# An attention and recurrence layer: bias folded into the input weights, the attended tile scaled on ScalarE, and the recurrent state written once in fp32

## What was changed

The bias products go. The tokens are shifted by 1 (`TOKEN_SHIFT`), and each column of U gets its mean taken out and the bias divided by 256 added: a normalised token sums to zero, so a token shifted by 1 times such a column gives the old product plus the bias. The means come from fp32 products in the setup (`input_means`). The scaled U is made once by VectorE in PSUM, and ScalarE takes its high part from there. ScalarE, no longer VectorE, scales the projected tile and takes its relu, a slot later (`attended_scaled`). The state is written once, in fp32, and its upper two bytes are read in place as bfloat16 with a stride of two elements.

```diff
+    TOKEN_SHIFT = 1.0
-    WHEN = {..., 'project': 4, 'attended': 4, ...}
+    WHEN = {..., 'project': 4, 'row_sums': 4, 'attended': 5, ...}
-    GATE_INPUTS = ((-1, 0, 14), (0, 14, 28), (1, 28, 42))
+    GATE_INPUTS = ((-1, 0, 12), (0, 12, 24), (1, 24, 36))
...
+        h_now_top = h_now[:, :, :].bitcast(b16)[:, :, 1::2]
+        h_all_top = h_all[:, :, :, :].bitcast(b16)[:, :, :, 1::2]
...
+            def centre_inputs():
+                dve.wait_ge(means_ready, 1)
+                first_two = U_raw[:, :, 0:2, :].rearrange("p k g n -> p k (g n)")
+                V.tensor_tensor(first_two, z_step[0][:, :].unsqueeze(1).broadcast_to((P, KC, 2 * C)), first_two, ALU.add)
+                V.tensor_tensor(U_raw[:, :, 2, :], z_step[1][:, 0:C].unsqueeze(1).broadcast_to((P, KC, C)), U_raw[:, :, 2, :], ALU.add)
+                for g, half in enumerate(halves):
+                    last = V.tensor_scalar(bias_raw[:, g, :], bias_raw[:, g, :], half * Z / C / TOKEN_SHIFT, None, ALU.mult)
+                link(last)
...
-            def scale_bias():
-            def split_bias():
+            def scaled_U(g):
+                dve.wait_ge(low_parts_done, g + 2)
+                bias = bias_raw[:, g, :].unsqueeze(1).broadcast_to((P, KC, C))
+                V.scalar_tensor_tensor(scaled_part(3 + g), U_raw[:, :, g, :], U_by[:, g:g + 1], bias, ALU.mult, ALU.add).then_inc(U_scaled, 1)
...
-            def attended_scaled(a):
+            def row_sums(a):
                 dve.wait_ge(projected, a + 1)
-                V.reciprocal(rsum[:, :], misc[:, 0:1]).then_inc(tail_chain, 1)
-                dve.wait_ge(tail_chain, 2 * a + 1)
-                V.tensor_scalar(misc[:, 1:C + 1], misc[:, 1:C + 1], rsum[:, :], 0.0, ALU.mult, ALU.max).then_inc(tail_chain, 1)
+                V.reciprocal(rsum[:, :], misc[:, 0:1]).then_inc(rsum_ready, 1)
             def attended_added(a):
-                dve.wait_ge(tail_chain, 2 * a + 2)
-                V.tensor_tensor(x_all[:, a, :], misc[:, 1:C + 1], x_all[:, a, :], ALU.add).then_inc(t_ready, 1)
+                dve.wait_ge(attended, a + 1)
+                V.tensor_tensor(x_all[:, a, :], attn[:, :], x_all[:, a, :], ALU.add).then_inc(t_ready, 1)
...
             def high_half(k, sig, count, two_h):
                 dve.wait_ge(sig.c_act, count)
-                V.scalar_tensor_tensor(h_hi[:, k, :], t_o[:, k, :], 1.0, t_c[:, k, :], ALU.add, ALU.mult).then_inc(sig.h_hi_ready, 1)
-                V.scalar_tensor_tensor(two_h[:, k, :], t_o[:, k, :], 1.0, t_c[:, k, :], ALU.add, ALU.mult).then_inc(sig.h_ready, 1)
+                V.scalar_tensor_tensor(two_h[:, k, :], t_o[:, k, :], 1.0, t_c[:, k, :], ALU.add, ALU.mult).then_inc(sig.h_hi_ready, 1)
-            def low_half(k, sig, count, two_h):
-                dve.wait_ge(sig.h_ready, count)
-                V.tensor_tensor(h_lo[:, k, :], two_h[:, k, :], h_hi[:, k, :], ALU.subtract).then_inc(sig.h_lo_ready, 1)
+            def low_half(k, sig, count, two_h, top):
+                dve.wait_ge(sig.h_hi_ready, count + 1)
+                V.tensor_tensor(h_lo[:, k, :], two_h[:, k, :], top[:, k, :], ALU.subtract).then_inc(sig.h_lo_ready, 1)
...
             def kept_hidden(n):
-                V.scalar_tensor_tensor(h_hi[:, :, dst], t_o[:, :, src], 1.0, z_tanh(n)[:, :, src], ALU.add, ALU.mult).then_inc(first.h_hi_ready, 1)
-                V.scalar_tensor_tensor(z_hidden(n), t_o[:, :, :], 1.0, z_tanh(n), ALU.add, ALU.mult).then_inc(first.h_ready, 1)
+                V.scalar_tensor_tensor(state_of(n)[:, :, dst], t_o[:, :, src], 1.0, z_tanh(n)[:, :, src], ALU.add, ALU.mult).then_inc(first.h_hi_ready, 1)
...
             def high_U(g):
-                A.activation(U_hi[:, :, g * C:(g + 1) * C], U_raw[:, :, g, :], ACT.Copy, scale=U_by[:, g:g + 1])
-                A.activation(scaled_part(3 + g), U_raw[:, :, g, :], ACT.Copy, scale=U_by[:, g:g + 1]).then_inc(U_high, 1)
+                act.wait_ge(U_scaled, g + 1)
+                A.activation(U_hi[:, :, g * C:(g + 1) * C], scaled_part(3 + g), ACT.Copy).then_inc(U_high, 1)
...
+            def attended_scaled(a):                      # on ScalarE
+                act.wait_ge(rsum_ready, a + 1)
+                wait(act, t_ready, a)
+                A.activation(attn[:, :], misc[:, 1:C + 1], ACT.Relu, scale=rsum[:, :]).then_inc(attended, 1)
...
             def project_out(a):
-                misc_free(t_ready, a + 1)
+                misc_free(attended, a + 1)
...
-            PRODUCTS = 1 + 3 * KC
+            PRODUCTS = 3 * KC
             def input_products(m, col, which, halved=False):
-                    if n == 0:
-                        a, b = bias_parts[:, w], ones2[:, :]
...
             def state_high(n):
-                        kept_part(n, j, V_lo, c, h_hi)
-                        kept_part(n, j, V_hi, c, h_hi)
+                        kept_part(n, j, V_lo, c, state_top(n - 1))
+                        kept_part(n, j, V_hi, c, state_top(n - 1))
...
+            def input_means():
+                pe.wait_ge(l_loaded, 16 * 9)
+                pe.wait_ge(ident_ready, 4)
+                for gates, area in ((slice(0, 2), z_step[0][:, 0:2 * C]), (slice(2, 3), z_step[1][:, 0:C])):
+                    for c in range(KC):
+                        last = E.matmul(area, mean_of[:, :], U_raw[:, c, gates, :].rearrange("p g n -> p (g n)"),
+                                        start=c == 0, stop=c == KC - 1)
+                last.then_inc(means_ready, 1)
```

More of the change, by code:

```diff
@@ L58, in metaformer_layer @@
     HIGH_V_AT, HIGH_U_AT = ((0, 1), (0, 4), (0, 6)), ((1, 1), (1, 2), (1, 3))
+    TOKEN_SHIFT = 1.0
     LEAD = 4
-    WHEN = {'copy_mix': 2, 'turn_mix': 3, 'copy_turned': 4, 'project': 4, 'attended': 4, 'stats': 6, 'roots': 7, 'norm': 9, 'turn_tokens': 10, 'high': 11, 'low': 10, 'turn_max': 6, 'row': 6, 'added': 5, 'root': 7, 'shifted': 7}
+    WHEN = {'copy_mix': 2, 'turn_mix': 3, 'copy_turned': 4, 'project': 4, 'row_sums': 4, 'attended': 5, 'stats': 6, 'roots': 7, 'norm': 9, 'turn_tokens': 10, 'high': 11, 'low': 10, 'turn_max': 6, 'row': 6, 'added': 5, 'root': 7, 'shifted': 7}
     STEP = {'state': 2, 'gates': 3, 'cell': 3, 'tanh': 5, 'hidden': 5, 'cell_sum': 4, 'hidden_lo': 5, 'state_lo': 2, 'state_o': 2}
-    GATE_INPUTS = ((-1, 0, 14), (0, 14, 28), (1, 28, 42))
+    GATE_INPUTS = ((-1, 0, 12), (0, 12, 24), (1, 24, 36))
     x_halves = x.rearrange("b h w c -> (b h w) c").rearrange("(g t j) c -> j g t c", j=PER, t=TILES)
@@ L89, in metaformer_layer @@
         U_hi, U_lo = sb("U_hi", [P, KC, 3 * C], h16), sb("U_lo", [P, KC, 3 * C], h16)
[L90 to L93, removed]
+        bias_raw = sb("bias_raw", [P, 3, C])
+        mean_of = sb("mean_of", [P, P])
         W_raw = sb("W_raw", [P, KC, 3, D])
@@ L104, in metaformer_layer @@
         bn_seen = sb("bn_seen", [P, 1])
-        peaks, l_peaks = sb("peaks", [P, 6]), sb("l_peaks", [P, 4])
+        peaks, l_peaks = sb("peaks", [P, 6]), sb("l_peaks", [P, 3])
         top_col, top_row = sb("top_col", [6, 1]), sb("top_row", [6, P])
@@ L110, in metaformer_layer @@
             sb("W_by", [P, 1]), sb("W_back", [P, 1]), sb("qkv_by", [P, 3]), sb("proj_by", [P, 3]), sb("score_by", [P, 1]))
-        span, inv_r, r_pow = sb("span", [P, 2]), sb("inv_r", [P, 2]), sb("r_pow", [P, 2])
+        span, inv_r = sb("span", [P, 1]), sb("inv_r", [P, 1])
         U_by = sb("U_by", [P, 3])
-        b_by, var_by, ones_by = (sb(name, [P, 1]) for name in ("b_by", "var_by", "ones_by"))
+        var_by = sb("var_by", [P, 1])
         x_all = sb("x_all", [P, TILES, C])
@@ L133, in metaformer_layer @@
         rsum = sb("rsum", [P, 1])
+        attn = sb("attn", [P, C])
         l_n = sb("l_n", [P, C])
@@ L143, in metaformer_layer @@
         h_all = sb("h_all", [P, KC, L, SEGS])
+        h_now = sb("h_now", [P, KC, SEGS])
+        h_now_top = h_now[:, :, :].bitcast(b16)[:, :, 1::2]
+        h_all_top = h_all[:, :, :, :].bitcast(b16)[:, :, :, 1::2]
         warm_h, warm_c = sb("warm_h", [P, KC, SEGS]), sb("warm_c", [P, KC, SEGS])
@@ L154, in metaformer_layer @@
         V_high, U_high, low_parts_done, edge_rows = sem("V_high"), sem("U_high"), sem("low_parts_done"), sem("edge_rows")
+        means_ready, U_scaled = sem("means_ready"), sem("U_scaled")
         x_loaded = [sem(f"x_loaded{g}") for g in range(GROUPS)]
@@ L164, in metaformer_layer @@
             sem("peak_scored"), sem("peak_read"), sem("max_ready"), sem("max_turned"), sem("max_rows"), sem("m_chain"))
-        scored, exp_done, low_done, mixed_chunk, mix_copied, mix_turned, mix_ready, projected, tail_chain, t_ready = (
+        scored, exp_done, low_done, mixed_chunk, mix_copied, mix_turned, mix_ready, projected, rsum_ready, attended, t_ready = (
             sem("scored"), sem("exp_done"), sem("low_done"), sem("mixed_chunk"), sem("mix_copied"), sem("mix_turned"), sem("mix_ready"), sem("projected"),
-            sem("tail_chain"), sem("t_ready"))
+            sem("rsum_ready"), sem("attended"), sem("t_ready"))
```

(127 more changed lines are left out.)

16 lines of the change are left out of this document (3 added, 13 removed).

## The computation

```python
x = x + conv(ln(x))                     # conv: attention of one head over 64*64 tokens
#   q, k, v = relu(x @ Wq + bq), relu(x @ Wk + bk), relu(x @ Wv + bv)    # 256 -> 32
#   conv = relu(softmax(q @ k.T) @ v @ Wo + bo)                          # 32 -> 256
t = x as 4096 tokens of 256 channels
t = t + ffn(ln(t))                      # ffn: a recurrence over the tokens
def step(h, c, x_t):
    i = sigmoid(x_t @ U_i + b_i + h @ V_i)
    g = tanh(x_t @ U_c + b_c + h @ V_c)
    o = sigmoid(x_t @ U_o + b_o + h @ V_o)
    c = h * c + i * g
    h = o * tanh(c)
    return h, c, h
# ln: (v - mean) / sqrt(var + eps) over the 256 channels, no learned factors
```

## The kernel as it stood

| | before |
|---|---|
| time, median of 3 runs | 597.01 us (593.53 to 649.33) |
| the profiled execution, its own time | 595.53 us |
| its span, slowest core | 593.6 us |
| TensorE busy / loading weights | 521.8 us (88%) / 459.1 us (77%) |
| VectorE busy | 485.7 us (82%) |
| ScalarE busy | 345.2 us (58%) |
| GpSimd busy | 333.8 us (56%) |
| granted TensorE clock, mean of the cores | 0.970 to 0.978 |

### Profiler output for the unedited kernel

How to read it: one execution, slowest core, us unless ns; L and a number is a source line. 1 busy time by engine, 2 the same in 40 slices (tenths; PEclk the granted TensorE clock), 3 DMA queues, 4 the chain that set the end, 5 groups by cost and what they waited for, 6 DMA issues and landing times.

```text
span 593.6 us, 27703 instructions; the slowest of 8 cores (589.8 to 593.6 us)
## 1 busy us (share of the span) xinstructions
PE 521.8 (88%) x11543; PEld 459.1 (77%) x11543; DVE 485.7 (82%) x1834; ACT 345.2 (58%) x879; POOL 333.8 (56%) x404
## 2 busy tenths in 40 slices
PE   0498667889999999999999999999998999999993
PEld 0365345778888888888888888888887999999993
DVE  1887598888888888888888888899876788888885
ACT  0589456656666666666666666666664344444442
POOL 7255456977877887787778778877883000000000
PEclk9999877999999999999999999999999999999997
DMA  6920000000000000000000000000000121111111
GB/s 120 223 74 2 2 1 1 2 4 4 2 4 3 3 4 3 3 3 4 4 4 2 4 4 2 4 4 2 4 4 3 41 56 33 33 30 30 31 30 29
DMA packets 12817, 12.15 MB, mean 20 GB/s; under 512 B 2705, under 2 KB 12690, under 8 KB 12690
## 3 DMA queue, kind: packets, MB, share of 16 engines
q1 hardware_dynamic: 12258, 10.33, 7.7%
q10 hardware_dynamic: 432, 0.02, 0.0%
HBM read 6.15 MB, written 4.19 MB: 17 GB/s over the span
## 4 chain that ended last, share of the span: by engine, by line
PE 61%; DVE 25%; ACT 4%; issue 4%; POOL 1%; DVEq 0%; POOLq 0%; ACTq 0%
DVE chunk_max L546 12%; PE bank L1199 10%; PE bank L1192 10%; PE bank L1124 7%; PE bank L1111 7%; PE bank L1216 6%; PE bank L1270 6%; PE bank L1135 3%; PE bank L1292 3%; DVE bank L633 2%; PE bank L1143 2%; PE bank L1054 2%; DVE x_all L637 2%; PE bank L1117 2%; PE bank L1164 1%
## 5 line engine op out<-in xcount | busy, mean ns | idle before, releaser
L376 POOL TENSOR_TENSOR probs_lo<-probs 128x512 f16<-128x512 f32 x256 | 259.9, 1041 | 75.9 <-ACT probs L928 75.8
L546 DVE TENSOR_REDUCE chunk_max<-bank 128x1 f32<-128x512 f32 x256 | 175.6, 688 | 34.1 <-PE bank L1111 33.9
L928 ACT ACTIVATE probs<-bank 128x512 f32<-128x512 f32 x256 | 148.5, 594 | 24.6 <-PE bank L1124 23.5
L1111 PE MATMUL bank<-keys,queries 128*128 128x512 f16 x256 | 100.3, 393 | 4.7 <-POOL queries L325 3.1
L1124 PE MATMUL bank<-queries,keys 128*128 128x128 f16 x1024 | 100.8, 222 | 1.4 <-ACT queries L922 1.4
L1216 PE MATMUL bank<-l_hi,U_lo 128*128 128x64 f16 x696 | 84.3, 193 | 0.0
L1216 PE MATMUL bank<-l_hi,U_hi 128*128 128x64 f16 x696 | 84.2, 193 | 0.0
L1216 PE MATMUL bank<-l_lo,U_hi 128*128 128x64 f16 x696 | 84.2, 193 | 0.0
L1216 PEld LDWEIGHTS bank<-l_hi,U_hi 128*128 128x128 f16 x696 | 64.4, 98 | 19.9
L1135 PE MATMUL bank<-vals,probs 128*128 128x66 f16 x1024 | 75.2, 196 | 1.5 <-ACT mix_q L932 1.5
L1124 PEld LDWEIGHTS bank<-queries,keys 128*128 128x128 f16 x1024 | 64.6, 99 | 3.5 <-ACT queries L922 2.2
(11 more groups left out here) (216 smaller groups left out, 1554.8 us busy)
## 6 DMA issues: line engine op xcount, KB each, us to landing
x_all<-in_x_dram SPq DMA_DIRECT2D x16, 256.0 KB, 9.3
out_dram<-y_out SPq DMA_DIRECT2D x64, 64.0 KB, 2.1
V_raw<-in_L_ffn_V_i_dram SPq DMA_DIRECT2D x1, 256.0 KB, 8.6
U_raw<-in_L_ffn_U_i_dram SPq DMA_DIRECT2D x1, 256.0 KB, 8.0
V_raw<-in_L_ffn_V_c_dram SPq DMA_DIRECT2D x1, 256.0 KB, 7.4
U_raw<-in_L_ffn_U_c_dram SPq DMA_DIRECT2D x1, 256.0 KB, 7.3
V_raw<-in_L_ffn_V_o_dram SPq DMA_DIRECT2D x1, 256.0 KB, 6.5
U_raw<-in_L_ffn_U_o_dram SPq DMA_DIRECT2D x1, 256.0 KB, 6.4
```

The lines of the kernel that those rows point to most:

```text
L376: pool.tensor_tensor(probs_lo[:, k % PARTS, :], probs[:, k % FULL, :], probs_top[:, k % FULL, :], ALU.subtract).then_inc(low_done, 1)
L546: V.tensor_reduce(chunk_max[:, c:c + 1], peak_bank(u, c)[:, :], AX.X, ALU.max).then_inc(peak_read, 1)
L928: A.activation(probs[:, k % FULL, :], score_ps[k % 2][:, :], ACT.Exp, bias=LN_SHIFT, scale=score_scale).then_inc(exp_done, 1)
L1111: E.matmul(peak_bank(u, c)[:, :], queries[:, u * P:(u + 1) * P], keys[:, c * CH:(c + 1) * CH], start=True, stop=True).then_inc(peak_scored, 1)
```

## Measured

Slower: a run takes 3.9% more time than it did.

The changed kernel takes 618.22 us (median of 4 runs, 617.65 to 618.92), against 595.61 us for the kernel before: a ratio of 1.039, with a 95% interval of 1.036 to 1.042. It is slower by 3.9%; 579 us was forecast. One of the four runs of the kernel before (649.33 us) was in a slower state of the chip: it counts in the median, and not in the ratio.

What follows compares the result with a forecast made beforehand. TensorE was taken to bound the first stage; in the tail it looked full, with the loop through ScalarE and VectorE nearly as long. Sum: 595 - 15 - 4 + 3 = 579 us, range 570 to 590.

Steps and rivals of the forecast that it cites:

- the single write of the state: Removing the state's second write, 0.29 us twice a tile, was called mostly off the chain; in the tail it brings little.
- The stage that attention and recurrence share: Until about 450 us: scaling moved to ScalarE and fewer bias products save 0.55 us a tile, about 15 us over 28 tiles.
- The wait of TensorE for the scaled tile: Before its turn of the maxima, TensorE waits for VectorE to scale and add a projected tile, about 0.58 us a tile.
- the twelve bias products: Shared stage: twelve go a tile, 0.35 us, about half of them in the part of the chain that TensorE makes.
- The recurrence alone: Tail: three bias products a step go, 0.16 us; slack allows 0.07 us a step, 4 us over 54 steps.
- The setup: Less VectorE bias work, but added fp32 mean products, centring and three fused scalings of U: an estimated 3 us more.
- The strided operand: Strongest counter-case: 24 upper-part products a step at half speed, 29 ns more each, near 645 us; over 2% slower given 0.08.

## Afterwards

### Why the prediction was wrong

The main cause of the outcome: the change moved the fp32 state of steps 0 to 57 from PSUM to SBUF. The two VectorE instructions that read it are `h_lo`, the subtraction that makes the state's low part, and `hc`, the product of state and cell state. They then had both inputs in SBUF, and such an instruction waited until the 512-column subtraction that GpSimd was running had ended. They went from 291 and 282 ns to 892 and 1123 ns (medians), twice each a tile; once a tile both stand on the chain of waits. Moving that tile alone, in the kernel before, cost 27 us (622.2 us); putting a second copy back into PSUM, in the changed kernel, brought 37.4 us (580.8 us).

Point by point:

- **The step that failed: the single write of the state was taken as work removed, "mostly off the chain" and free.** It looked at the write of 0.29 us that went and kept, without a reason, the old prices of the two readers that stayed. The readers' input changed its memory: one got dearer by 0.60 us, the other by 0.84 us. VectorE's busy time rose by 32.6 us with 208 instructions fewer. The pair on the chain (0.99 and 1.12 us at 304 us) is 1.5 us dearer, once a tile; the stage that attention and recurrence share is 36.6 us longer than with the copy put back into PSUM, 1.3 us for each of 29 tiles.
- **The stage that attention and recurrence share, forecast 15 us shorter, became 28.1 us longer.** With the copy back in PSUM it was 319.0 us against 327.5, 8.5 us shorter. So this term was also too large by itself. The wait of TensorE for the scaled tile did go (0.58 us a tile to none), and the twelve bias products did. But TensorE then waited for the state: between 200 and 400 us its weight loads waited 14.9 us, against 4.0 in the kernel before, and its products 4.7 us. That this is what held back the rest is argued, not shown.
- **The recurrence alone, forecast 4 us shorter, became 5.2 us shorter.** The reading that only part of the products' time would come back was right: three products of 0.055 us went from each step, 0.16 us, and 0.10 us a step came back (0.07 was said).
- **The setup, forecast 3 us longer, did not change measurably:** up to the first `hc` it took 122.3 us before and 121.8 us after, with 118 to 122 us on the other cores of both. That the new scalings of U and the centring just took the place of the work on the biases is a reading of the code; no run took them out.
- **The strided operand (the state's upper halves, read in place by TensorE), named as the strongest risk (645 us), cost next to nothing:** 24 products of 64 columns take 0.71 and 0.76 us between 500 and 506 us, against 0.70 and 0.71 us on the dense float16 operand. That is some 2 ns a product, where 29 were feared.
- With the copy put back into PSUM the kernel took 580.8 us, near the forecast of 579 us. That agreement is partly luck: this kernel still has the second write that the forecast had taken out, its shared stage gained 8.5 us and not 15, and the setup (0.6 us shorter, not 3 longer) and the recurrence alone (5.6 us shorter, not 4) made up for most of it.

The rule is in the Trainium skill, on the page "SBUF — State Buffer", section "SBUF: two separate sides": the engines' shared pair of ports is an exclusive lock, and a VectorE instruction with two SBUF inputs and a GpSimd instruction that reads SBUF shut each other out for a whole instruction. The trace agrees: `h_lo` and `hc` ended 0.14 to 0.15 us after the GpSimd instruction beside them, and with GpSimd's instructions cut from 1085 to 637 ns the wait shortened with them, `hc` from 1123 to 697 ns. GpSimd waited in its turn: a subtraction that began 0.05 us behind the addition to `x_all` took 1.26 us, not 1.04.

The trace of the kernel before held this wait already. Its product `i * g` (L656) has both inputs in SBUF. In 54 of 58 cases it began with no subtraction running and took 289 to 293 ns; in the other four a subtraction was running, and it took 392 to 868 ns and ended 0.155 to 0.157 us behind it:

```profile
L656 DVE SCALAR_TENSOR_TENSOR bank<-t_all x58: 289/290/868, 117.5 to 447.7; 128x128 f32<-128x128 f32 x58
...
442.48 1.04 POOL L376 TENSOR_TENSOR probs_lo<-probs 128x512 f16<-128x512 f32 x1
...
442.81 0.87 DVE L656 SCALAR_TENSOR_TENSOR bank<-t_all 128x128 f32<-128x128 f32 x1
```

The instructions of the shared stage that read the state all had a `bank` as one of their inputs, and GpSimd was busy 56% of the span, nearly all of it before 450 us.

### What to carry to other kernels

When a change moves a tile between PSUM and SBUF, price its readers anew, not only its writer: look up where each other input lies and what GpSimd does at that time. A mean hides the case: look at the longest duration of instructions of the same kind in the trace you have. Beside a busy GpSimd, keep one input of every two-input VectorE instruction in PSUM, even at the price of an extra write; here 58 extra writes of 0.29 us made the kernel 37 us faster. If that can't be had, shorter GpSimd instructions shorten the wait, which is as long as what is left of one. That has its price: in halves GpSimd's subtractions summed to 309.1 us, not 271.6, and GpSimd became what the kernel waited for (598.6 us, where one tile in PSUM gave 585.8).

### What the runs showed of the hardware

- Of VectorE's two-input instructions, those with both inputs in SBUF waited, and beside GpSimd's subtraction only. The product `hc` with both inputs in SBUF took 1123 ns beside GpSimd and 284 ns without it; with one input in PSUM it took 274 ns beside GpSimd. Not every GpSimd instruction did this: in 27 cases `i * g` began while GpSimd's one-column root (0.55 us, inputs in SBUF) was running, and took 289 to 290 ns.
- The wait goes both ways: whichever instruction began first ran on, and the other ended late (`hc` 1123 ns for 284; the subtraction beside `x_all` 1.26 us for 1.04).
- The waits of two such instructions in a row do not merge. The first ends 0.15 us after a GpSimd instruction, by which time the next one has begun, and the second waits for all of that one: hence 1121 to 1139 ns in all of the 48 products on `h_now`, however the first one fell (741 to 991 ns). Where GpSimd had no next subtraction ready, the second took 279 ns (every second step of the kernel before with its state in SBUF, up to 411 us).
- A bfloat16 moving operand that reads every second element, the upper halves of fp32 values, streamed nearly as fast as a dense float16 one: 0.71 and 0.76 us against 0.70 and 0.71 for 24 products of 64 columns.
